# Adds into the output: waiting for the direct forerunner only where the expert changes

## The edit

The one semaphore that counted all adds becomes four, taken in turn (`landed`, by tile number modulo 4). An add always waits for the add two before it. For the add directly before it, it waits on a count from a third row of the table: where the expert changes the count is the one that the forerunner's landing reaches, elsewhere it is 16 lower, which an earlier add on the same semaphore has reached. Adds 1 to 4 always wait for their forerunner. GpSimd loads the count into a register before each later add. The row is worked out by two more operations on VectorE and copied to the table by a third; one more constant is loaded.

```diff
+        step(nc.vector.tensor_tensor(found[:, 2, 1:], found[:, 0, 1:], found[:, 0, 0:TILES - 1], ALU.not_equal))
...
+        step(nc.vector.scalar_tensor_tensor(out=found[:, 2, 1:], in0=found[:, 2, 1:], scalar=16.0, in1=turns[:, 1:], op0=ALU.mult, op1=ALU.add))
...
-        nc.vector.tensor_copy(table[:, :, :], found[0:1, :, :]).then_inc(table_set, 1)
+        nc.vector.tensor_copy(table[:, 0:2, :], found[0:1, 0:2, :]).then_inc(table_set, 1)
+        nc.vector.tensor_copy(table[:, 2, 1:], found[0:1, 2, 1:]).then_inc(table_set, 1)
...
+LANES = 4
...
+    landed = [sem(f"landed{i}") for i in range(LANES)]
+    def add_of(n):
+        return landed[n % LANES], 16 * (n // LANES + 1)
...
         for n in range(TILES):
+            if n > LANES:
+                turn_of = pool.value_load(table[0:1, 2, n:n + 1], min_val=16, max_val=16 * TILES)
             pool.wait_ge(res_set, n + 1)
-            if n > 0:
-                pool.wait_ge(added, 16 * n)
+            if n >= 2:
+                pool.wait_ge(*add_of(n - 2))
+            if n > LANES:
+                pool.wait_ge(landed[(n - 1) % LANES], turn_of)
+            elif n > 0:
+                pool.wait_ge(*add_of(n - 1))
             pool.indirect_dma_start(out, bass.IndirectOffsetOnAxis(token[:, n:n + 1], 0), res[n % PIECES][:, :], None,
-                                    bounds_check=TOKENS - 1, oob_is_err=False, compute_op=ALU.add).then_inc(added, 16)
+                                    bounds_check=TOKENS - 1, oob_is_err=False, compute_op=ALU.add).then_inc(landed[n % LANES], 16)
...
             if n >= PIECES:
-                dve.wait_ge(added, 16 * (n - PIECES + 1))
+                dve.wait_ge(*add_of(n - PIECES))
             nc.vector.tensor_scalar(res[n % PIECES][:, :], down_banks[n % 2], y[:, n, D + 1:D + 2], None, ALU.mult).then_inc(res_set, 1)
...
+ "turns": np.tile(16.0 * ((np.arange(TILES, dtype=np.float32) - 1) // LANES), (P, 1)).astype(np.float32),
```

More of the change, by code:

```diff
@@ L998, in second_block @@
     steps39, upto = sb("steps39", [P, TILES]), sb("upto", [P, E_, E_])
-    lane = sb("lane", [P, 1])
+    lane, turns = sb("lane", [P, 1]), sb("turns", [P, TILES])
     var1, std1 = sb("var1", [P, QT, B]), sb("std1", [P, QT, B])
@@ L1030, in second_block @@
     stride, fewer = sb("stride", [P, E_ - 1]), sb("fewer", [P, E_ - 1])
-    found, past = prod[:, 6, 0:2 * TILES].rearrange("p (r n) -> p r n", r=2), prod[:, 7, 0:TILES]
+    found, past = prod[:, 6, 0:3 * TILES].rearrange("p (r n) -> p r n", r=3), prod[:, 7, 0:TILES]
     T_bank, T2_bank = narrow[0:2]
@@ L1096, in _ @@
                 sp.dma_start(dst[:, :, :].rearrange("p k n -> p (k n)").bitcast(F32), split_dram[name][n]).then_inc(small_in[i], 16)
-        for tile, name in ((iota, "iota"), (base[0], "region"), (below.bitcast(mybir.dt.uint16), "below"), (every.bitcast(mybir.dt.uint16), "every"), (steps39, "steps39"), (lane, "lane")):
+        for tile, name in ((iota, "iota"), (base[0], "region"), (below.bitcast(mybir.dt.uint16), "below"), (every.bitcast(mybir.dt.uint16), "every"), (steps39, "steps39"), (lane, "lane"), (turns, "turns")):
             sp.dma_start(tile[:, :], io[name]).then_inc(const_in, 16)
@@ L1328, in _ @@
                 if j == 0:
-                    dve.wait_ge(const_in, 16 * 8)
+                    dve.wait_ge(const_in, 16 * 9)
                 if j > 1:
@@ L1415, in _ @@
         settle()
-        dve.wait_ge(table_set, 1)
+        dve.wait_ge(table_set, 2)
     @block.tensor
@@ L1516, in experts_block @@
     y_hi_set, y_lo_set, gelu_set, h_hi_set, h_lo_set, res_set = (sem(n) for n in ("y_hi_set", "y_lo_set", "gelu_set", "h_hi_set", "h_lo_set", "res_set"))
-    added, kept, token_set = sem("added"), sem("kept"), sem("token_set")
+    landed = [sem(f"landed{i}") for i in range(LANES)]
+    kept, token_set = sem("kept"), sem("token_set")
+    def add_of(n):
+        return landed[n % LANES], 16 * (n // LANES + 1)
     block = ctx.enter_context(nc.Block())
@@ L1527, in _ @@
             sp.dma_start(y[:, n, :].bitcast(U32), list_dram[bass.ds(start, P), :]).then_inc(y_in[n % SLOTS], 16)
-        sp.wait_ge(added, 16 * TILES)
+        for n in range(TILES - LANES, TILES):
+            sp.wait_ge(*add_of(n))
     @block.gpsimd
@@ L1676, in tables @@
             "region": np.tile(TOKENS * experts, (P, 1)), "below": np.where(rows[:, None] < rows[None, :], one, np.uint16(0)),
-            "every": np.full((P, P), one), "tokid": np.ascontiguousarray(tokid), "steps39": np.tile(np.arange(TILES, dtype=np.float32), (P, 1)), "lane": rows[:, None],
+            "every": np.full((P, P), one), "tokid": np.ascontiguousarray(tokid), "steps39": np.tile(np.arange(TILES, dtype=np.float32), (P, 1)), "lane": rows[:, None], "turns": np.tile(16.0 * ((np.arange(TILES, dtype=np.float32) - 1) // LANES), (P, 1)).astype(np.float32),
             "upto": np.tile((experts[None, :, None] >= experts[None, None, :]).astype(np.float32), (P, 1, 1))}
@@ L1696, in program @@
         w2 = [ctx.enter_context(nc.sbuf_tensor(f"w2_{n}", [P, E_, FC, D], F32R)) for n in ("hi", "lo")]
-        table = ctx.enter_context(nc.sbuf_tensor("table", [1, 2, TILES], I32))
+        table = ctx.enter_context(nc.sbuf_tensor("table", [1, 3, TILES], I32))
         keep = ctx.enter_context(nc.sbuf_tensor("keep", [P, TILES], I32))
```

## What the kernel has to compute

```python
gate = jax.nn.softmax(logits, axis=-1)
top_probs, top_idx = jax.lax.top_k(gate, TOP_K)              # 2 of 8 experts, 2048 tokens
h_mid = jax.nn.gelu(jnp.einsum('th,ehf->etf', x, moe_w1))    # 256 -> 512
expert_out = jnp.einsum('etf,efh->eth', h_mid, moe_w2)       # 512 -> 256
weights = jnp.sum(jnp.where(top_idx[None] == e_ids, top_probs[None], 0.0), axis=-1)
moe_out = jnp.einsum('eth,et->th', expert_out, weights)
return hidden_after_attn + moe_out
```

## Where the time went without the edit

| what | value |
|---|---|
| median of 3 runs | 919.74 us (916.18 to 922.07) |
| the profiled execution's own time | 918.15 us |
| its span | 916.3 us |
| TensorE / VectorE / ScalarE / GpSimd busy | 76% / 63% / 53% / 40% |
| adds into the output | 39, starting from 736.4 to 911.8 us |
| TensorE busy, 735 to 755 us | 20.00 of 20 us |
| TensorE busy, 860 to 890 us | 21.50 of 30 us |
| TensorE busy, 890 to 908 us | 0 of 18 us |

### Profiler output for the unedited kernel

How to read it: one execution, slowest core, us unless ns; L and a number is a source line. 1 busy time by engine, 2 the same in 40 slices (tenths; PEclk the granted TensorE clock), 3 DMA queues, 4 the chain that set the end, 5 groups by cost and what they waited for, 6 DMA issues and landing times. The chain is left out here.

```text
span 916.3 us, 12814 instructions
## 1 busy us (share of the span) xinstructions
PE 695.4 (76%) x4120; PEld 409.7 (45%) x4120; DVE 573.3 (63%) x969; ACT 488.0 (53%) x953; POOL 363.3 (40%) x272
## 2 busy tenths in 40 slices
PE   4336689998999989995888986467763399998850
PEld 3323234433444334442233323467662288886640
DVE  5918677777777777774788821487876155554420
ACT  2010456777677775773657774566632366665520
POOL 4854506184061840424999500001435123333333
PEclk9676689999999999997999989688795599999985
DMA  9384310724338552396887500992238363222211
GB/s 276 150 219 186 116 71 11 212 81 160 126 142 276 200 207 95 121 288 259 277 278 271 207 1 1 310 396 26 74 66 269 94 141 66 25 30 28 28 20 15
DMA packets 54479, 133.27 MB, mean 145 GB/s; under 512 B 8374, under 2 KB 25318, under 8 KB 50430
## 3 DMA queue, kind: packets, MB, share of 16 engines
q1 hardware_dynamic: 32944, 73.49, 24.3%
q0 software_dynamic: 17360, 37.92, 15.8%
q10 hardware_dynamic: 4112, 21.06, 6.6%
HBM read 82.09 MB, written 70.70 MB: 167 GB/s over the span
## 5 line engine op out<-in xcount | busy, mean ns | idle before, releaser
L707 DVE TENSOR_REDUCE mx<-wide 128x2 f32<-128x1024 f32 x256 | 307.0, 1223 | 113.7 <-PE wide L830 112.7
L578 ACT ACTIVATE probs<-narrow 128x512 f32<-128x512 f32 x512 | 273.8, 598 | 112.1 <-PE narrow L857 110.6
L857 PE MATMUL narrow<-qst,kst 51*128 51x512 f32 x512 | 172.9, 480 | 28.9 <-ACT probs L578 14.5
L830 PE MATMUL wide<-kst,qst 49*128 49x512 f32 x512 | 157.0, 469 | 22.6 <-DMA kst<-k_pieces 10.4
L857 PEld LDWEIGHTS narrow<-qst,kst 51*128 51x128 f32 x512 | 72.5, 190 | 188.2 <-ACT probs L578 122.6
L872 PE MATMUL values<-probs,vaug 128*17 128x512 f32 x1024 | 140.6, 622 | 0.7 <-ACT probs L578 0.7
L1536 POOL DMA_INDIRECT out<-res,token x39 | 61.2, 1569 | 136.7 <-DVE res L1593 86.1
L830 PEld LDWEIGHTS wide<-kst,qst 49*128 49x128 f32 x512 | 65.8, 197 | 42.9 <-DVE mx L707 25.4
L428 POOL TENSOR_TENSOR turn_b<-turn_a,tab 128x1024 f32<-128x1024 f32 x10 | 24.2, 2420 | 126.9 <-ACT turn_a L572 126.3
L1124 POOL DMA_DIRECT2D out<-h x4 | 5.3, 1337 | 133.2 <-DVE h L1307 133.2
L1561 ACT ACTIVATE h_hi<-narrow 128x512 fp32r<-128x512 f32 x39 | 23.3, 598 | 61.2 <-PE narrow L1638 60.0
(11 more groups left out here) (249 smaller groups left out, 1312.4 us busy)
## 6 DMA issues: line engine op xcount, KB each, us to landing
list_rows<-in_w ACTq DMA_DIRECT2D x19, 1024.0 KB, 5.5
kst<-k_pieces SPq DMA_DIRECT2D x14, 784.0 KB
k_pieces<-turn_a SPq DMA_DIRECT2D x16, 512.0 KB, 4.4
w_hi<-w_hi SPq DMA_DIRECT2D x16, 512.0 KB
w_lo<-w_lo SPq DMA_DIRECT2D x16, 512.0 KB
qst<-q_pieces SPq DMA_DIRECT2D x14, 384.0 KB
turn_a<-in_w POOLq DMA_DIRECT2D x10, 512.0 KB, 5.6
w_hi<-turn_b POOLq DMA_DIRECT2D x10, 512.0 KB, 3.2
```

Source lines behind the costliest of these rows:

```text
L578: nc.scalar.activation(probs[:, n % NP, :], narrow[ring_no["score", n] % 3][:, :], ACT.Exp, scale=DK ** -0.5).then_inc(exp_done, 1)
L707: last = nc.vector.tensor_reduce(mx[quad % 2][:, qt, :, hp, kh], slot[:, :, :], axis=AX.X, op=ALU.max)
L830: last = nc.tensor.matmul(slot[:, i, :], qst[u % 3][r:r + R_MAX, h, P * qt:P * qt + P], kst[u % 3][r:r + R_MAX, h, 512 * kh:512 * kh + 512 ...
L857: nc.tensor.matmul(narrow[ring_no["score", n] % 3][:, :], kst[u % 3][r:r + R_ALL, h, P * kt:P * kt + P], qst[u % 3][r:r + R_ALL, h, :], st ...
```

## Forecast, written ahead of the run

The adds' order bounded the kernel; with two in flight TensorE would. From the first scaling at 735.1 us, 38 tiles at 3.64 us give 873.4, plus 1.3 the last add at 874.7, 37 us less: 883 us from 919.74, between 877 and 895.

## Measured

The kernel now needs 3.7% less time.

The median is 887.17 us (879.81 to 890.6, 4 runs) against 920.9 us before (4 runs): a ratio of 0.9629, 95% interval 0.9569 to 0.9689, or 34 us less (1 - 0.9629 = 0.0371 of 920.9), by the interval 29 to 40. The profiled execution took 885.93 us, with a span of 884.1 us.

The account below looks back on a forecast made before the run.

Parts of the forecast that it names:

- What bounds the kernel: Expert tiles before the change: adds start 4.61 us apart against TensorE's 3.64 us per tile, the last add at 911.8 us.
- One reading of the prediction: Expert tiles before the change: TensorE sets the pace until about 811 us, then the chain is add, scaling, add.
- its sum: End of the expert tiles: last scaling at 873.4 instead of 890.2 us, last add at 874.7 instead of 911.8, 37 us less.
- The pace with two in flight: Adds within an expert: one can follow after half of 4.61, about 2.3 us; seven changes of expert still pay 4.61.
- TensorE as the floor: Expert tiles after the change: TensorE's pace of 3.64 us per tile should hold for all 39 tiles.
- The strongest way to no gain: Before each add: register load takes about 2.5 us on GpSimd, time near 921 us; within 1% was given 0.05.
- The other half of that risk: Adds in flight together slow each other to over 4.6 us apiece, time near 921 us; within 1% was given 0.05.
- The step that was off: Start of the expert tiles: first scaling at 735.1 us, from which the last scaling was put 38 tiles later at 873.4.

## Review

### Why the prediction was nearly right, and where it was off

**The main cause.** Before the change, each add into the output waited until the one before had landed, and this chain of 39 adds, 4.6 us apart, set the end: 175.4 us from the first to the last. With two in flight within an expert the adds need 2.4 us each when they have a backlog, so TensorE's 3.67 us per tile sets the pace, and the same stretch takes 139.3 us. That is 36.1 us less; the first add came 3.8 us later in this execution (740.2 after 736.4), and what is left is the 32.2 us by which the two profiled spans differ (916.3 and 884.1). With the second add in flight forbidden again and everything else of the change left in, the kernel took 921.49 us and its adds 176.6 us.

**What bounds the kernel.** The prediction held that the add's pace, not TensorE, sets the end before, although TensorE is busy for 76% of the span. Right: with twelve result buffers instead of six in the kernel before, TensorE was through at its own pace (last scaling 138.9 us after the first), and the time stayed at 919.35 us. More buffers only make the queue ahead of the adds longer. One reading of the prediction was off here, though its sum does not rest on it: it has the chain go over from TensorE to the adds at about 811 us, and then from add through scaling to add. That is how the profile's chain runs, but the adds of the kernel before hold each other up from the second one on, when the buffers were far from full:

```profile
736.40 1.62 POOL L1536 DMA_INDIRECT out<-res,token  x1 [20.97 <-DVE res L1593]
741.25 1.59 POOL L1536 DMA_INDIRECT out<-res,token  x1 [3.23 <-DMA out<-res,token]
746.02 1.56 POOL L1536 DMA_INDIRECT out<-res,token  x1 [3.18 <-DMA out<-res,token]
```

The scalings in the chain after 811 us ran beside that order and did not lengthen it: with twelve buffers, where almost no scaling had to wait for an add, the adds came 4.66 us apart in the mean, and with six 4.62. Of the 4.6 us, 3.8 are the landing and about 0.8 the way from a landing to the next start on GpSimd (899.32 to 900.15 us in the kernel before, with no scaling left to do).

**The pace with two in flight.** Forecast was half of 4.61 us, 2.3 per add; 2.43 was measured between 772.63 and 777.48 us, on two adds only, as the backlog was gone soon after. The adds hardly slow each other down. In the kernel that kept every second wait, where they flew in pairs, the second of a pair let its successor go after 4.67 us in the median of thirteen pairs, and the median from issue to landing was 3.8 us, as in the kernel before. The Trainium skill (DMA: Bandwidth & Descriptors, section "Anatomy of one DMA — SWDGE (gpsimd) path") puts most of a small transfer's time into waiting for the receipt of the last write, and its fit, 2.0 us and the bytes by 436 GB/s, would make 2.3 us of the 128 KB here, an estimate by that page. This trace has a median of 3.8 us from issue to landing for the adds of the kernel before, so the figure doesn't hold for them. A time that is mostly such a wait would fit with two adds overlapping almost freely; no run here separates the wait from the bytes.

**TensorE as the floor.** Forecast was 3.64 us per tile from the first tile to the last; the adds came 3.67 us apart in the mean (139.3 by 38). Right in kind, and 1 us short over the whole stretch. That this is a floor, and that the gain does not grow with every wait taken away, is shown by the kernel that relaxed only every second wait: it kept the whole gain, 883.99 us.

**The other side.** The strongest way to no gain was a slow register load on GpSimd before each add. It did not come: the first add that has a load ahead of it (763.59 us) started 0.30 us after the work of the one before on GpSimd, just the gap that the scatters into the lists have without any load. The other half of that risk, adds that slow each other down to over 4.6 us apiece, did not come either, as said above. Nor did the operations for the table cost anything: from the start of the last scatter to the first register load of the expert tiles on SyncE it was 4.21 us before (714.46 to 718.67) and 4.22 after (718.98 to 723.20).

**The step that was off.** The sum took the start of the first scaling, 735.1 us, over from the profile before. In the profile after it came at 738.8, 3.7 us later, and that, with the 1 us of pace, is why the last add started at 879.5 and not at the forecast 874.7 us. It is luck of the execution: the profiled one took 885.93 us, the four after lie between 879.81 and 890.6, and whether the same delay makes up the median's 4 us over the forecast 883 no trace shows. The delay arose before any changed instruction ran. The second block's first load was issued 5.2 us later, of which 3.7 were left at the first scaling; first the kernel before, then the kernel after (start us, us, what):

```profile
572.67 0.37 SPq L1093 DMA_DIRECT2D lncol<-in_lncol  x1
```

```profile
577.84 0.37 SPq L1093 DMA_DIRECT2D lncol<-in_lncol  x1
```

That is at the end of a stretch of the cross-attention in which TensorE's clock was lower. The two kernels in the same order, from 550 us on (stretch, length, busy us and instructions of TensorE, its weight loads, VectorE, ScalarE and GpSimd, TensorE's granted clock, DMA share, GB/s):

```profile
550.00:560.00 10.00, 8.09 (x46) 2.15 (x45) 0.00 (x0) 7.91 (x16) 0.00 (x0) 1.00 0.01 2
560.00:570.00 10.00, 5.67 (x35) 4.36 (x36) 2.12 (x4) 1.70 (x3) 0.00 (x0) 0.87 0.00 0
```

```profile
550.00:560.00 10.00, 9.38 (x33) 2.31 (x33) 0.00 (x0) 5.68 (x12) 0.00 (x0) 0.50 0.01 2
560.00:570.00 10.00, 6.47 (x25) 2.72 (x21) 0.68 (x2) 2.22 (x3) 0.00 (x0) 0.50 0.00 0
```

The granted clock is 1.00, the upper level of 2.4 GHz, and then 0.87 in the mean before, and 0.50, the lower level of 1.2 GHz, after. From 540 to 550 us TensorE had been busy for 8.64 us of 10 before and 8.52 after, so hardly otherwise. It isn't the change: the same load was issued at 579.52 us in the kernel before with twelve buffers, and at 575.25 and 570.76 us in two kernels with the change in which all adds, or every second one, wait again. In all five profiles the stretch was shorter where the clock stayed up. From TensorE's last but one turn of an attention result to this load it is 32.8 us in the kernel before and in the one with the change in which all adds wait, which both had a clock of 1.00 from 550 to 560 us. In the other three, whose clock there was 0.50, 0.50 and 0.66, it is 40.0 us (the kernel after), 36.3 (every second add waits) and 37.5 (twelve buffers). Why the clock falls in one execution and not in another stays open.

**Why four semaphores.** The Trainium skill (the same page, section "Why a DMA increments its semaphore by 16 and not by 1") advises one semaphore for each slot in flight, since a count on a shared one can be reached by a later transfer's parts. No run here tried a shared one.

### What to carry to other kernels

Where each transfer waits for the landing of the one before, compare their pace (landing plus the way to the next issue) with the pace of the engine that feeds them: if theirs is longer (here 4.6 us against 3.6), the order of the transfers is the bottleneck, however busy that engine looks. Buffers between the two then only lengthen the queue; a second transfer in flight wherever the data allowed it moved the limit here to the feeding engine. The relief need not be complete: once the mean pace of the transfers is under that engine's, the waits that are left cost nothing, and here half of them could stay.

### What was not expected of the hardware

Two adds in flight had hardly a price: an add's successor went 4.67 us after it in the median with another add in flight alongside, and 4.61 us where adds ran alone; in the kernel after, while its backlog lasted, the add two places on followed after 4.84 and 4.85. And a moment ahead of all that the change touches moved by up to 8.8 us between profiled executions (the second block's first load between 570.76 and 579.52 us), a quarter of the change's whole effect. The clock has a part in it: a group of eight matmuls of the cross-attention took 1.05 us at the full clock and 1.91 us at the lower one. The two rows, first of the kernel before, then of the kernel after:

```profile
557.97 1.05 PE L872 MATMUL values<-probs,vaug 128*17 128x512 f32 x8
```

```profile
558.90 1.91 PE L872 MATMUL values<-probs,vaug 128*17 128x512 f32 x8
```
